# Attention stage of a fused block: the turned stacks of q and k written by transposing DMAs instead of TensorE, with the copies, the loads and PE's order rearranged

## Chip, cores and metric

One core of a Trainium2 chip. The metric is the device time of one execution in microseconds, median of the runs. Engines are named as in the profile: PE is TensorE, DVE VectorE, ACT ScalarE, POOL GpSimd, SP SyncE.

## The reference

Input x is 8 sequences of 512 tokens with 128 channels in float32. Three layers follow one another:

```python
x = x + 0.5 * ffn(layernorm(x))     # top-1 router over 16 experts, 128 -> 512 -> 128, gelu, capacity 320
x = x + attn(layernorm(x))
x = x + 0.5 * ffn(layernorm(x))     # the same experts again
# attn: 8 query heads, 4 key/value heads, head size 16, rope on q and k
scores = einsum('bhtd,bhsd->bhts', q, k) * SCALE
qp = einsum('bht3,h3->bht', q[..., :3], head_dirs); kp likewise from k
scores = scores + head_scales[h] * qp[..., :, None] * kp[..., None, :]
allowed = (j <= i) & ((j < 4) | (j >= i - 127))      # window of 128, and 4 sink tokens
out = softmax(where(allowed, scores, -inf)) @ v, then @ Wo
```

## The kernel before

Tokens lie in 32 tiles of 128, four to a sequence ("block" b, tile t = 0..3). The program has five parts: router of the first ffn, its experts, attention with the router of the second ffn woven in, the experts again, and the write-back. The change touches the attention part.

**Stacks.** q and k in float32 are split into three bfloat16 parts whose products add up to float32 accuracy. `bend` (DVE, line 1292) adds the head directions to q and makes `part1` and `rest`; `stack` (line 1308) makes `part2` and copies the parts six times over into `qs` (per tile 128 x 8 heads x 96) and `ks` (128 x 4 x 96): per tile two copies for q (1319, 1320) and two for k (1321, 1322), and per half block two subtractions (1316, 1317). PE turns each head's 128 x 96 into 96 x 128 in PSUM bank b4 (`turn_q` line 687, `turn_k` line 694), ACT copies the result to `qT` and `kT` (1016, 1037). Rows 96 to 107 of `qT` hold the negated row maxima in three parts (`turn_max` line 743, ACT copy 1051) and those of `kT` constant ones, loaded once by DMA (471), so that the turned scores come out with the maximum already subtracted.

**A step.** All engines run a software pipeline of one tile per step; step k = 4b + t works on five tiles at once: scores of c = k+1, stacks of d = k+2, turned scores of k, values of e = k-1, output of f = k-2. PE's order in a step is written out by hand (line 801): `sink_values` (t = 1), `scores`, `sink_scores`, `turn_sinks`, `turn_q`, `turn_sums`, `turned_scores` h = 0, `values` h = 0, `turn_k`, `turned_scores` h = 1, `r_logit` (t = 0) or `r_ranks` (t = 2), `turn_max`, `turn_out`, `values` h = 1, `r_turn` (t = 3), `project`, `a_project` (t = 0, 1), `a_turn` (t = 3). Their lines in the profile: scores 711, turn_q 691, turn_sums 788, turned scores 737 and 740, values 772 and 780, turn_k 697, r_logit 558, r_ranks 566, turn_max 747, turn_out 794, project 799, a_project 683, a_turn 676, sink_values 759.

**What orders the engines.** `scores` and `turned_scores` share the PSUM pair `sc`: the turned scores of half h wait until DVE has taken the maxima of the new scores in that half (`s_maxed`, line 732), and the next scores wait for ACT's exponentials. Each PSUM bank has a `Bank` object: who takes it next waits for the last user's reader. Bank b6 is used by `turn_sums` (read by DVE's `output`, which signals `o_normed`), `turn_max` (read by ACT's copy 1051), `a_turn`, `a_project` (read by ACT's 983 and 984) and `turn_sinks`; b7 by `sink_scores` and `sink_values`, `r_logit`, `r_ranks` (after DVE's `psd`, line 1290) and `project` (read by DVE's `add`, line 1328). `project` needs ACT's copy of what `turn_out` turned (1003).

DVE's step: maxima of c (eight reductions, line 1267), the maximum's split (1273 to 1286), `psd`, `output` of f (1333, 1336), then by t the stacks, means, routing, and last `add` of f. ACT's step: sums copy (991), sinks copy (997), qT copy, exp h = 0 (1024 or 1027), normalise, kT copy, exp h = 1, out copy (1003), normalise (897), maxima copy (1051), psk exp (1057), then at t = 0, 1 the qkv copies (983, 984), at t = 3 `r_copy` and `anT` (1066). POOL's step: `vaug` copy (1492, waits for `pv_ready` of the step's `values`), at t = 1 `arstd` (1437) and the rotation of q and k (435 to 438), and scatters (1447). DVE's `shift` (anbias, 1135) at the start of step t = 2 waits for `arstd`.

**SP** issues all plain transfers: the eight loads of x1, one waiting for the other (517), the eight fills of the second slot table with `fresh` (520), then the writes of finished blocks (524).

Of the kernel before, what the change touches and what calls it, by code (L numbers as in the profile page):

```python
# [17 lines left out]
BF16 = mybir.dt.bfloat16  # L18
# [33 lines left out]
def constants():  # L52
# [46 lines left out]
    rows = np.zeros((MR, KV, T), np.float32)  # L99
    for r in range(MR):  # L100
        rows[r, r // 3] = 1.0
    bf16 = mybir.dt.np(BF16)
    return (np.concatenate(list(tabs.values()), 1), at, np.concatenate(list(tabs16.values()), 1).astype(bf16), ath,
            rows.astype(bf16))
# [46 lines left out]
def macaron(nc, x, Wq, Wk, Wv, Wo, head_scales, head_dirs, gate_w, w1, w2, out):  # L151
    cf, at, ch, ath, kr_ones = constants()
    cf_d = nc.inline_tensor(cf, "tables")
    ch_d = nc.inline_tensor(ch, "tables16")
    ones_d = nc.inline_tensor(kr_ones, "max_rows")
    cf_d, ch_d, ones_d = (a.ap() if hasattr(a, "ap") and callable(a.ap) else a for a in (cf_d, ch_d, ones_d))
# [12 lines left out]
    with ctx:  # L169
# [81 lines left out]
        part1 = sb("part1", [P, TB, H + KV, HD], BF16)  # L251
        part2 = sb("part2", [P, TB, H + KV, HD], BF16)
        rest = sb("rest", [P, TB, H + KV, HD])
        qs = sb("qs", [P, TB, H, KR], BF16)
        ks = sb("ks", [P, TB, KV, KR], BF16)
        qT = sb("qT", [KR + MR, KV, G, TB, P], BF16)
        kT = sb("kT", [KR + MR, KV, TB, P], BF16)
# [21 lines left out]
        b4h = b4[:, :].bitcast(BF16)  # L279
# [63 lines left out]
        q_turned = sem("q_turned")  # L343
        q_copied = sem("q_copied")
        k_turned = sem("k_turned")
        k_copied = sem("k_copied")
# [22 lines left out]
        N_WEIGHTS = 7  # L369
# [74 lines left out]
        def _(sp):  # L444
# [26 lines left out]
            sp.dma_start(kT[KR:KR + MR].rearrange("r k t p -> r k (t p)"), ones_d).then_inc(weights_in, 16)  # L471
# [43 lines left out]
            for b in range(B):  # L515
# [3 lines left out]
            for a in range(PAIRS):  # L519
                sp.dma_start(slots_p[1][a], fresh[:]).then_inc(fresh_out[1], 16)  # L520
            for b in range(B):

                sp.wait_ge(x_added, TB * (b + 1))
                sp.dma_start(out_b[b], xall[:, TB * b:TB * (b + 1), :]).then_inc(out_written, 16)
# [6 lines left out]
        def _(pe):  # L531
# [155 lines left out]
            def turn_q(n, t, bb, b, d):  # L687
                pe.wait_ge(a_stacked, bb * 2 + (t // 2 + 1))
                bank4.take(pe, b, q_copied, lambda b: b * TB + d + 1)
                for h in range(H):  # L690
                    last = turn(b4h[0:KR, P * h:P * (h + 1)], qs[:, t, h, :], identb)  # L691
                last.then_inc(q_turned, 1)

            def turn_k(n, t, b, d):
                bank4.take(pe, b, k_copied, lambda b: b * TB + d + 1)
                for j in range(KV):
                    last = turn(b4h[0:KR, P * j:P * (j + 1)], ks[:, t, j, :], identb)
                last.then_inc(k_turned, 1)

            def scores(n, t):  # L700

                pe.wait_ge(k_copied, n + 1)
# [13 lines left out]
            def sink_scores(t, b):  # L716

                bank7.take(pe, b, ps_diff, lambda b: b * ST + t)
# [3 lines left out]
                for h in range(H):  # L722
                    last = mm(cols[:, h, :], qT[0:KR, h // G, h % G, t, :], kT[0:KR, h // G, 0, 0:SINKS],
                              start=(t > 1 and h == 0), stop=(h == H - 1), skip_group_check=True)
                last.then_inc(sink_ready, 1)

            def turned_scores(n, t, h, more):
# [5 lines left out]
                for jj in range(2):  # L733
# [5 lines left out]
                    for kb in range(lo, 2):  # L739
                        last = mm(bank[:, kb], kT[:, j, t - 1 + kb, :], qT[:, j, :, t, :], start=False, stop=(kb == 1), skip_group_check=True)  # L740
# [9 lines left out]
            def turn_sinks(t, bb, b):  # L750
                pe.wait_ge(ps_exp, bb * ST + t)
                bank6.take(pe, b, ps_copied, lambda b: b * ST + t if t < ST else b * ST)
                turn(b6[0:H * SINKS, 0:P], psk[t % 2][:, :], ident).then_inc(ps_turned, 1)
# [47 lines left out]
            def step(b):  # L801
                for t in range(TB):
# [12 lines left out]
                    if has(d, TILES):  # L815
                        turn_q(d, td, bd, b, t + 2)
# [6 lines left out]
                    if has(d, TILES):  # L823
                        turn_k(d, td, b, t + 2)
# [21 lines left out]
                    if t == 3 and has(b + 3, B):  # L846
                        a_turn(b + 3, b)
                        if isinstance(b, int) and b < -1:

                            warm(2 if b == -3 else 5)  # L850
# [40 lines left out]
        def _(act):  # L891
# [94 lines left out]

            def sums_copy(f):
# [5 lines left out]
            def sinks_copy(e, turned):  # L993
# [3 lines left out]
                nc.scalar.copy(pskT[:, :], b6[0:H * SINKS, 0:P]).then_inc(ps_copied, 1)  # L997
# [7 lines left out]
            def step(b):  # L1005
                for t in range(TB):
# [7 lines left out]
                    if has(d, TILES):  # L1014
                        act.wait_ge(q_turned, d + 1)
                        nc.scalar.copy(qT[0:KR, :, :, td, :].rearrange("r k g q -> r (k g) q"),  # L1016
# [537 lines left out]
```

## Time and profile before

| | |
|---|---|
| three runs | 582.86 us median (580.91 to 588.99) |
| profiled execution | 585.87 us, of it 583.9 us from the first to the last instruction |
| busy | PE 475.6, DVE 349.9, ACT 315.8, POOL 222.2 us |
| attention, from the first scores to the last | 183.6 to 454.2 us |

Each line of the timeline gives start and duration in microseconds, engine, line of the kernel, operation, what it writes and reads, and how often merged; in brackets stands how long the engine had been idle and what released it. The start of the first `scores` instruction (L711) is used as the start of a step.

### The profile page before, as it was taken

The numbers are of one execution on the slowest core, as the hardware profiler recorded it, in microseconds if no ns is written. First come the engines' busy times: TensorE is split into PE (matmuls) and PEld (weight loads), VectorE is DVE, ScalarE is ACT, GpSimd is POOL, SyncE is SP. The second block draws the span as 40 slices with busy tenths as digits, with TensorE's granted clock in tenths as the row PEclk, the third lists the DMA queues.
The fourth block names the chain that finished last, engine by engine and source line by source line (L and its number), as shares of the span: only waits on it lengthen the run. The fifth ranks groups of instructions, "written<-read, shape, count | busy, mean of one in ns | idle before, by whom it ended". The sixth has DMA issues, their size and how long they took to land.

```text
span 583.9 us, 11047 instructions
## 1 busy us (share of the span) xinstructions
PE 475.6 (81%) x3089; PEld 314.7 (54%) x3092; DVE 349.9 (60%) x1848; ACT 315.8 (54%) x627; POOL 222.2 (38%) x267
## 2 busy tenths in 40 slices
PE   4445399999374889999899998999999965999991
PEld 3334177777233546556565565656555542777770
DVE  5656123342239787877979889778867563243420
ACT  5345054444134477676776867768686632444440
POOL 2767303545635050330514417153111451054555
PEclk9999999999877599989999999999999996999997
DMA  8831235554336000000000000000000112455540
GB/s 290 266 119 48 72 113 157 173 179 140 96 90 241 0 2 1 20 1 2 19 6 24 10 12 26 8 24 16 12 22 11 37 46 58 132 159 173 157 128 30
DMA packets 44697, 45.59 MB, mean 78 GB/s; under 512 B 4919, under 2 KB 34000, under 8 KB 44616
## 3 DMA queue, kind: packets, MB, share of 16 engines
q1 hardware_dynamic: 40040, 36.79, 20.6%
q0 software_dynamic: 4608, 8.22, 4.1%
q8 instruction: 22, 0.36, 0.3%
q14 instruction: 27, 0.22, 0.1%
HBM read 29.27 MB, written 19.17 MB: 83 GB/s over the span
## 4 chain that ended last, share of the span: by engine, by line
PE 47%; DVE 28%; issue 9%; DMA 5%; ACT 5%; POOL 4%; SPq 1%; POOLq 0%; DVEq 0%; ACTq 0%
PE sc L603 12%; PE b L613 11%; DVE junk L1267 11%; PE b L772 3%; PE sc L711 2%; POOL slots L1447 2%; DMA slots<-pay,slot_i 2%; PE sc L539 2%; PE b L683 2%; PE b L592 2%; ACT qT L1051 2%; PE b L627 1%; ACT xn L897 1%; PE b L780 1%; PE sc L737 1%
## 5 line engine op out<-in xcount | busy, mean ns | idle before, releaser
L1267 DVE CUSTOM_DVE_ANT_0 junk<-sc,cht 128x256 bf16<-128x256 f32 (+1 forms) x256 | 82.2, 386 | 9.5 <-PE sc L711 7.9
L1447 POOL DMA_INDIRECT slots<-pay,slot_i x64 | 63.6, 994 | 38.0 <-issue 20.7
L948 ACT ACTIVATE hT<-sc 128x320 f32<-128x320 f32 x128 | 56.0, 438 | 37.9 <-PE sc L603 27.0
L1492 POOL COPY vaug<-vall 128x64 f32<-128x64 f32 x32 | 8.5, 269 | 178.1 <-PE b L780 113.3
L603 PE MATMUL sc<-enT,w1s 128*128 128x320 f32 x256 | 74.1, 433 | 0.7 <-DVE enT L1230 0.4
L613 PE MATMUL b<-hT,w2s 128*128 128x320 f32 x256 | 73.8, 433 | 0.0
L1467 POOL DMA_INDIRECT x<-yrow,ytok x40 | 38.9, 973 | 55.0 <-DVE yrow L1240 45.2
L772 PE MATMUL b<-probs,vaug 128*32 128x256 f32 x448 | 59.8, 386 | 0.0
L1467 POOL DMA_INDIRECT out<-yrow,ytok x40 | 39.0, 974 | 54.3 <-DVE yrow L1240 44.6
L1024 ACT ACTIVATE probs<-sc 128x1024 f32<-128x1024 f32 x48 | 49.1, 1023 | 18.3 <-PE sc L740 18.3
L603 PEld LDWEIGHTS sc<-enT,w1s 128*128 128x128 f32 x256 | 47.5, 190 | 20.0 <-issue 2.0
L613 PEld LDWEIGHTS b<-hT,w2s 128*128 128x128 f32 x256 | 47.4, 190 | 17.7
L1222 DVE TENSOR_SCALAR en<-rows 128x128 f32<-128x128 f32 (+1 forms) x80 | 22.3, 365 | 55.3 <-DMA rows<-slots 55.2
L955 ACT COPY yT<-b 128x320 f32<-128x320 f32 x32 | 13.6, 426 | 71.8 <-PE b L613 37.4
L737 PE MATMUL sc<-cht 128*128 128x512 bf16 (+1 forms) x128 | 45.7, 363 | 3.0 <-DVE mx L1267 2.2
L740 PE MATMUL sc<-qT,kT 108*128 108x256 bf16 x224 | 45.8, 277 | 0.0
L1240 DVE SCALAR_TENSOR_TENSOR yrow<-b,rows 128x128 f32<-128x128 f32 x80 | 22.1, 343 | 39.1 <-PE b L627 39.1
L1016 ACT COPY qT<-b 96x1024 bf16<-96x1024 bf16 x32 | 32.2, 1008 | 18.3 <-PE b L691 18.3
L539 PE MATMUL sc<-cht 128*128 128x512 bf16 x40 | 15.3, 536 | 29.2 <-DMA slots<-pay,slot_i 16.8
L897 ACT ACTIVATE xn<-xall,nbias,rstd 128x128 f32<-128x128 f32 x64 | 27.2, 485 | 18.8 <-DVE nbias L1135 18.7
L1051 ACT COPY qT<-b 12x1024 bf16<-12x1024 bf16 x32 | 32.2, 1005 | 2.0 <-PE b L747 1.3
L711 PE MATMUL sc<-kT,qT 96*128 96x256 bf16 (+1 forms) x256 | 32.5, 274 | 0.7 <-ACT kT L1037 0.7
(162 smaller groups left out, 944.0 us busy)
## 6 DMA issues: line engine op xcount, KB each, us to landing
w1s<-in_L_ffn_w SPq DMA_DIRECT2D x32, 256.0 KB, 2.9
w2s<-in_L_ffn_w SPq DMA_DIRECT2D x32, 256.0 KB, 2.8
slots<-fresh SPq DMA_DIRECT2D x16, 330.0 KB, 4.7
rows<-slots SPq DMA_DIRECT2D x16, 330.0 KB, 3.4
xall<-in_L_attn_x SPq DMA_DIRECT2D x8, 256.0 KB, 4.0
xall<-x SPq DMA_DIRECT2D x8, 256.0 KB, 2.8
out<-xall SPq DMA_DIRECT2D x8, 256.0 KB, 2.2
slots<-pay,slot_i POOLq DMA_INDIRECT x64, 2.4
```

The lines of the kernel that those rows point to most:

```text
L603: mm(hid[f], w1s[a][:, P * f:P * (f + 1)], enT[:, :, HALF * a:HALF * (a + 1)], start=True, stop=True).then_inc(e_hid, 1)
L613: last = mm(yps[a], w2s[a][:, f, :], hT[a][:, f, :], start=(f == 0), stop=(f == FC - 1))
L711: last = mm(bank[:, g, lo:2 * P], qT[0:KR, j, g, t, :], kT[0:KR, j, t - 1:t + 1, :] if t else kT[0:KR, j, t, :], start=(g == 0), stop=(g = ...
L737: mm(bank[:, lo:], identb, tab16["turned_window"].rearrange("p (b q) -> p b q", b=2)[:, lo:].unsqueeze(2).to_broadcast([P, 2 - lo, G, P]), ...
L740: last = mm(bank[:, kb], kT[:, j, t - 1 + kb, :], qT[:, j, :, t, :], start=False, stop=(kb == 1), skip_group_check=True)
L772: last = mm(b5[2 * HD * j:2 * HD * (j + 1), 0:G * P], vaug[:, t - 1 + kb, j, :], probs[t % 2][:, j, kb].rearrange("p g q -> p (g q)"), sta ...
L948: nc.scalar.activation(hT[a][:, f, :], hid[f], ACT.Gelu_apprx_tanh).then_inc(e_gelu, 1)
L1024: nc.scalar.activation(probs[t % 2][:, 2 * h:2 * h + 2].rearrange("p j b g q -> p j (b g q)"), sc[h][:], ACT.Exp).then_inc(st_exp, 1)
L1051: nc.scalar.copy(qT[KR:KR + MR, :, :, tc, :].rearrange("r k g q -> r g k q"), b6h[KR:KR + MR, 0:G * P].rearrange("r (g q) -> r g q", g=G). ...
L1267: ins = v.tensor_tensor_reduce(junk[:, H // 2 * h + i, lo:], sc[h][:, i // G, 2 * P * (i % G) + lo:2 * P * (i % G + 1)], tab16["window"][: ...
L1447: gp.indirect_dma_start(out=slots_d[phase], out_offset=bass.IndirectOffsetOnAxis(ap=slot_i[s][:, t:t + 1], axis=0), in_=pay[s][:, t, :], i ...
L1467: gp.indirect_dma_start(out=to, out_offset=bass.IndirectOffsetOnAxis(ap=ytok[u][:, c:c + 1], axis=0), in_=yrow[u][:, c, :], in_offset=None ...
```

## The change

- `turn_q`, `turn_k` and the copies to `qT` and `kT` go. SP issues, per tile, two transposing DMAs: `qs[:, t]` (128 x 1024 bfloat16) to `qT`, `ks[:, t]` (128 x 512) to `kT`. For this each head's 96 columns are padded to 128; POOL fills the padding at the start of the program (zeros, and ones where the maxima's rows need them), and the load of the ones goes.
- The stack copies move: q's two per tile to ACT (`fill_q`, after exp h = 0), k's two per tile to POOL (`fill_k`, first in its step). DVE keeps `part1`, `rest`, `part2` and the two subtractions. `part1` and `part2` have two buffers.
- The keys of the four sink tokens are copied on ACT to `kS` once per block (t = 3).
- SP's loads of x1 after the third, the fills of the slot table and the writes of out are issued between the transposing DMAs.
- PE's order: `a_turn`, `a_project` go from the end of the step to behind `turned_scores` h = 1 and `r_logit` or `r_ranks`; `turn_out` goes behind `values` h = 1, `turn_max` to the end of the step. `turn_sinks` goes from bank b6 to b4. ACT's qkv, anT and r_copy copies stand ahead of the maxima copy accordingly.

```diff
-        part1 = sb("part1", [P, TB, H + KV, HD], BF16)
+        part1 = [sb(f"part1_{i}", [P, TB, H + KV, HD], BF16) for i in range(2)]
...
-        qs = sb("qs", [P, TB, H, KR], BF16)
+        qs = sb("qs", [P, TB, H, P], BF16)
+        ks = sb("ks", [P, TB, KV, P], BF16)
+        qT = sb("qT", [P, KV, G, TB, P], BF16)
+        kT = sb("kT", [P, KV, TB, P], BF16)
...
@@ sync
+            def turn_q(d, b, t):
+                sp.wait_ge(a_stacked, b * 2 + t // 2 + 1)
+                sp.wait_ge(q_filled, d + 1)
+                wait(sp, q_in, d * 16)
+                wait(sp, st_ready, (d - 3) * 2)
+                sp.dma_start_transpose(qT[:, :, :, t, :].rearrange("r k g q -> r (k g) q"), qs[:, t].rearrange("p h c -> p (h c)")).then_inc(q_in, 16)
+            def turn_k(d, b, t):
+                sp.wait_ge(k_filled, d + 1)
+                if t == 0:
+                    wait(sp, k_sink, b)
+                wait(sp, k_in, d * 16)
+                wait(sp, st_ready, (d - 2) * 2)
+                sp.dma_start_transpose(kT[:, :, t, :], ks[:, t].rearrange("p h c -> p (h c)")).then_inc(k_in, 16)
+            for b in range(3):
+                load_x1(b)
+            sp.wait_ge(padded, 2)
+            for b in range(-1, B):
+                for t in range(TB):
+                    d = b * TB + t + 2
+                    if has(d, TILES):
+                        turn_q(d, d // TB, d % TB)
+                        turn_k(d, d // TB, d % TB)
+                    if t == 2 and has(b + 4, B):
+                        load_x1(b + 4)
+                    if b in (0, 1):
+                        sp.dma_start(slots_p[1][b * TB + t], fresh[:]).then_inc(fresh_out[1], 16)
+                    if t == 3 and has(b - 1, B):
+                        sp.wait_ge(x_added, b * TB)
+                        sp.dma_start(out_b[b - 1], tiles((b - 1) * TB, TB)).then_inc(out_written, 16)
@@ tensor
             def scores(n, t):
-                pe.wait_ge(k_copied, n + 1)
+                wait_apart(pe, q_in, n * 16 + 16)
+                wait_apart(pe, k_in, n * 16 + 16)
...
-                bank6.take(pe, b, ps_copied, lambda b: b * ST + t if t < ST else b * ST)
+                bank4.take(pe, b, ps_copied, lambda b: b * ST + t if t < ST else b * ST)
...
-                    if has(d, TILES):
-                        turn_q(d, td, bd, b, t + 2)
...
-                    if has(d, TILES):
-                        turn_k(d, td, b, t + 2)
...
-                    if has(c, TILES):
-                        turn_max(c, b, t + 1)
+                    if t == 3 and has(b + 3, B):
+                        a_turn(b + 3, b)
...
+                    if t < 2 and has(b + 2, B):
+                        a_project(b + 2, b, t)
...
+                    if has(e, TILES):
+                        values(e, te, 1, be)
                     if has(f, TILES):
                         turn_out(f, b, t - 2)
-                    if has(e, TILES):
-                        values(e, te, 1, be)
                     if t == 3 and has(b - 1, B):
                         r_turn(b - 1 + B, b, lambda i: i - 1 + B, bank4, b4, (b - 1 + B) * TB)
                     if has(f, TILES):
                         project(f, b, t - 2)
...
+                    if has(c, TILES):
+                        turn_max(c, b, t + 1)
@@ scalar
+            def fill_q(bb, t):
+                act.wait_ge(a_parted, bb + 1)
+                wait(act, q_in, ((bb - 1) * TB + t + 1) * 16)
+                nc.scalar.copy(q5[:, t, :, 0:3, :], part1[bb % 2][:, t, 0:H].unsqueeze(2).to_broadcast([P, H, 3, HD]))
+                nc.scalar.copy(q5[:, t, :, 3:5, :], part2[bb % 2][:, t, 0:H].unsqueeze(2).to_broadcast([P, H, 2, HD])).then_inc(q_filled, 1)
...
+                        if h == 0 and has(k + TB, TILES):
+                            fill_q(b + 1, t)
+                        if h == 0 and t == 3 and has(b + 1, B):
+                            wait_apart(act, k_in, (b + 1) * (16 * TB) + 16)
+                            wait_apart(act, sink_ready, (b + 1) * ST)
+                            nc.scalar.copy(kS[:], kT[0:KR, :, 0, 0:SINKS]).then_inc(k_sink, 1)
@@ gpsimd
+            gp.memset(qs[:].rearrange("p t h c -> p (t h c)"), 0.0).then_inc(padded, 1)
+            link(gp.memset(ks[:].rearrange("p t h c -> p (t h c)"), 0.0))
...
+            def fill_k(bb, t):
+                pool.wait_ge(a_parted, bb + 1)
+                wait(pool, k_in, ((bb - 1) * TB + t + 1) * 16)
+                gp.tensor_copy(k5[:, t, :, 1:6:2, :], part1[bb % 2][:, t, H:].unsqueeze(2).to_broadcast([P, KV, 3, HD]))
+                gp.tensor_copy(k5[:, t, :, 0:5:4, :], part2[bb % 2][:, t, H:].unsqueeze(2).to_broadcast([P, KV, 2, HD])).then_inc(k_filled, 1)
```

## Rows read from the trace of the kernel before

**Rows 1.** Busy time of each engine in one stretch of attention (windows)

```profile
290.00:330.00 40.00, 37.17 (x320) 23.81 (x318) 35.20 (x202) 30.57 (x58) 14.78 (x20) 1.00 0.05 15
```

**Rows 2.** PE's timeline, one block of four steps and the next step's start

```profile
291.27 0.61 PE L711 MATMUL sc<-kT,qT 96*128 96x128 bf16 x8
...
299.90 1.04 PE L711 MATMUL sc<-kT,qT 96*128 96x256 bf16 x8
...
301.11 0.61 PE L691 MATMUL b<-cht,qs 128*96 128x128 bf16 x8
301.71 0.41 PE L788 MATMUL b<-cft,ou 128*128 128x128 f32 x2
302.15 0.27 PE L737 MATMUL sc<-cht 128*128 128x256 bf16 x1
...
304.78 1.04 PE L558 MATMUL b<-gwT,xnT 128*128 128x16 f32 x8 [0.23 <-DVE psd L1290]
...
305.95 0.33 PE L794 MATMUL b<-cft,on 128*128 128x128 f32 x1
...
309.46 1.05 PE L711 MATMUL sc<-kT,qT 96*128 96x256 bf16 x8
...
314.78 0.27 PE L747 MATMUL b<-cht,nm 128*12 128x128 bf16 x2 [0.24 <-DVE on L1336]
...
316.93 1.10 PE L683 MATMUL b<-wqkv,anT 128*128 128x256 f32 x4 [0.63 <-ACT qT L1051]
317.87 1.04 PE L711 MATMUL sc<-kT,qT 96*128 96x256 bf16 x8
...
324.08 0.19 PE L566 MATMUL b<-onehot,cht 128*128 128x64 bf16 x1 [0.71 <-DVE psd L1290]
...
326.93 0.61 PE L711 MATMUL sc<-kT,qT 96*128 96x128 bf16 x8
```

**Rows 3.** DVE's timeline in the same block: first of eight maxima, and output

```profile
300.54 0.42 DVE L1267 CUSTOM_DVE_ANT_0 junk<-sc,cht 128x256 bf16<-128x256 f32 x1 [0.85 <-PE sc L711]
...
314.34 0.29 DVE L1336 TENSOR_TENSOR on<-b,rden 128x128 f32<-128x128 f32 x1
```

**Rows 4.** Groups of instructions by line and form, 250 to 450 us

```profile
L1016 ACT COPY qT<-b 96x1024 bf16<-96x1024 bf16 x23 | 23.2, 1008 | 9.2 <-PE b L691 9.2
L1051 ACT COPY qT<-b 12x1024 bf16<-12x1024 bf16 x23 | 23.1, 1005 | 0.6
...
L1037 ACT COPY kT<-b 96x512 bf16<-96x512 bf16 x23 | 13.2, 572 | 5.1 <-PE b L697 5.1
...
L697 PE MATMUL b<-cht,ks 128*96 128x128 bf16 x90 | 9.6, 228 | 0.0
```

**Rows 5.** ACT's timeline: out copies at t = 0 and t = 2, normalise behind

```profile
306.32 0.27 ACT L1003 COPY oT<-b 128x128 f32<-128x128 f32 x1 [1.11 <-PE b L794]
...
325.25 0.88 ACT L897 ACTIVATE an<-xall,anbias,arstd 128x128 f32<-128x128 f32 x2
```

**Rows 6.** All engines' timeline, a later block without `a_project`: from project to sink_values

```profile
445.55 0.49 PE L799 MATMUL b<-wo,oT 128*128 128x128 f32 x2
...
446.42 0.40 PE L759 MATMUL b<-vaug,cft 4*32 4x128 f32 x2 [0.38 <-DVE xall L1328]
```

**Rows 7.** POOL's timeline at the end of step t = 1

```profile
316.42 1.20 POOL L1437 TENSOR_TENSOR arstd<-aveps,nhalf 128x4 f32<-128x4 f32 x1
```

**Rows 8.** DMA: queue, packets, MB, share of 16 engines; one issue with KB, us to landing

```profile
q1 hardware_dynamic: 40040, 36.79, 20.6%
...
out<-xall SPq DMA_DIRECT2D x8, 256.0 KB, 2.2
```

**Rows 9.** POOL's timeline at the start of the program

```profile
1.52 0.31 POOL L1433 MEMSET vaug<- 128x256 f32 x1
...
16.38 1.17 POOL L1447 DMA_INDIRECT slots<-pay,slot_i  x1 [5.36 <-DMA slots<-fresh]
```

More of the change, by code:

```diff
@@ L98, in constants @@
         o += c
-    rows = np.zeros((MR, KV, T), np.float32)
-    for r in range(MR):
-        rows[r, r // 3] = 1.0
     bf16 = mybir.dt.np(BF16)
     return (np.concatenate(list(tabs.values()), 1), at, np.concatenate(list(tabs16.values()), 1).astype(bf16), ath,
-            rows.astype(bf16))
+            )
 class Count:
@@ L514, in _, with load_x1 @@
                 sp.wait_ge(e_scattered[u], 16 * PC * PAIRS // 2)
-            for b in range(B):
+            def load_x1(b):
                 wait(sp, x1_in, 16 * b)
                 sp.dma_start(xall[:, TB * b:TB * (b + 1), :], x1_b[b]).then_inc(x1_in, 16)
[L519 to L524, printed above, removed]
+            def turn_q(d, b, t):
[27 more added lines that the diff above has]
+                        sp.dma_start(out_b[b - 1], tiles((b - 1) * TB, TB)).then_inc(out_written, 16)
+            sp.wait_ge(x_added, TILES)
+            sp.dma_start(out_b[B - 1], tiles((B - 1) * TB, TB)).then_inc(out_written, 16)
             experts(1)
@@ L739, in turned_scores @@
                     for kb in range(lo, 2):
-                        last = mm(bank[:, kb], kT[:, j, t - 1 + kb, :], qT[:, j, :, t, :], start=False, stop=(kb == 1), skip_group_check=True)
+                        last = mm(bank[:, kb], kT[0:KR + MR, j, t - 1 + kb, :], qT[0:KR + MR, j, :, t, :], start=False, stop=(kb == 1), skip_group_check=True)
                 last.then_inc(st_ready, 1)
@@ L840, in step @@
                         project(f, b, t - 2)
-                    if t < 2 and has(b + 2, B):
-                        a_project(b + 2, b, t)
-                        if t == 1 and isinstance(b, int) and b == -2:
-                            warm(5)
[L846 to L850, printed above, removed]
+                    if has(c, TILES):
+                        turn_max(c, b, t + 1)
             def closing():
@@ L1034, in step @@
                             normalise((b - 1) * TB, xn, rstd[0], nbias, r_xn, (0, 1))
-                        if h == 0 and has(d, TILES):
-                            act.wait_ge(k_turned, d + 1)
-                            nc.scalar.copy(kT[0:KR, :, td, :], b4h[0:KR, 0:KV * P].rearrange("r (k q) -> r k q", k=KV)).then_inc(k_copied, 1)
+                        if h == 0 and has(k + TB, TILES):
[4 more added lines that the diff above has]
+                            nc.scalar.copy(kS[:], kT[0:KR, :, 0, 0:SINKS]).then_inc(k_sink, 1)
+                    if t == 3 and has(b + 3, B):
+                        act.wait_ge(a_turned, b + 4)
+                        wait(act, a_qkv, (b + 3) * 2)
+                        nc.scalar.copy(anT[:].rearrange("p t c -> p (t c)"), b6[:, :]).then_inc(a_xnT, 1)
+                    if t < 2 and has(b + 2, B):
+                        qkv_copy(b + 2, t)
                     if has(f, TILES):
@@ L1057, in step @@
                             nc.scalar.activation(psk[tc % 2][:, :], psd[:].rearrange("p h s -> p (h s)"), ACT.Exp).then_inc(ps_exp, 1)
-                    if t < 2 and has(b + 2, B):
-                        qkv_copy(b + 2, t)
-                    if t == 3 and has(b - 1, B):
-                        r_copy(b - 1 + B)
-                    if t == 3 and has(b + 3, B):
-                        act.wait_ge(a_turned, b + 4)
-                        wait(act, a_qkv, (b + 3) * 2)
-                        nc.scalar.copy(anT[:].rearrange("p t c -> p (t c)"), b6[:, :]).then_inc(a_xnT, 1)
                     if t == 0 and has(b - 2, B):
@@ L1433, in _ @@
             gp.memset(vaug[:, :, :, HD:2 * HD], 1.0)
+            gp.memset(qs[:].rearrange("p t h c -> p (t h c)"), 0.0).then_inc(padded, 1)
+            link(gp.memset(ks[:].rearrange("p t h c -> p (t h c)"), 0.0))
+            for j in range(KV):
+                ins = gp.memset(ks[:, :, j, KR + 3 * j:KR + 3 * j + 3], 1.0)
+            ins.then_inc(padded, 1)
             def rstds(g, ve, r, var, done):
@@ L1487, in step @@
                     d = k + 2
+                    if has(k + TB, TILES):
+                        fill_k(b + 1, t)
                     if has(d, TILES):
```

85 lines of the change are left out of this document (37 added, 48 removed).

## Prediction

> **What bounds the kernel now.** I read the page's slices and the windows first, to see which stage the change touches and what is busy there. In attention PE is busy 37.2 of 40 us and DVE 35.2, at a granted clock of 1.00 (2.4 GHz); ACT has 30.6 and POOL 14.8 [rows 1]. By that, PE looks like the bound and less PE work like a gain. So next comes PE's own timeline, to see where in a step PE works and where it is held. The steps of one block start at 291.27 (t = 3), 299.90 (t = 0), 309.46 (t = 1), 317.87 (t = 2) and 326.93: 8.63, 9.56, 8.41 and 9.06 us, 35.66 per block [rows 2]. The blocks around it repeat this period, so one block can stand for all. The third view is DVE's timeline: the reader is to see that DVE starts its eight maxima 0.64 us after the scores begin (300.54 against 299.90), each 0.35 us behind the last [rows 3], so the first half is released after four, at some 2.2 us. And PE starts the turned scores exactly there: 302.15 - 299.90 = 2.25 us [rows 2]. What PE does between scores and turned scores fills a wait for DVE. Three more places in the step are gates of DVE's as well: `r_logit` (waits for psd), `turn_max` (waits for output), `r_ranks` (psd again, 0.71 us idle) [rows 2]. In t = 0, 1, 2 the pacemaker is the chain scores, maxima, split, psd, output; PE's queue only fills it.
>
> **What goes.** Per tile PE loses eight turns of q, 0.60 us from 301.11 to the next instruction at 301.71 [rows 2], and four of k, some 0.26 us in the queue (0.228 each for itself, overlapping [rows 4]): 0.86 us, 27.5 us over 32 tiles. ACT loses copies of 1.008 and 0.572 us [rows 4] per tile. The q turns stand ahead of the 2.25 us gate: without them PE reaches the turned scores at about 1.65 us and waits. Worth 0.1 us, since the scores and maxima stay. The k turns stand behind it, 0.26 us earlier, but at t = 0 and t = 2 PE then waits for psd, at t = 1 for output, at the same time as before. So what remains of 0.86 us is next to nothing at t = 0, 1, 2 and some 0.3 at t = 3, where the maxima are short. DVE loses its stack copies, but at t = 0 and 1 these lie behind output and ahead of `add`, which waits for PE's project anyway: nothing. I take 0 for all of it but the terms below.
>
> **What the new order adds, step by step.** *turn_out to project.* Between them stands ACT's copy: turn_out starts at 305.95, the copy at 306.32 for 0.27 [rows 2, 5], so project can start 0.7 us after turn_out. Before, `values` h = 1 filled this. Now project follows directly; turn_out itself takes 0.33, so PE idles 0.4 us. This holds at t = 0, 1, 2 (at t = 3 `r_turn` stands between).
>
> t = 0: r_logit starts at 4.88 as before, all pieces behind it are the same: plus 0.4. Then `sink_values` needs bank b7, which project has and `add` frees: where no `a_project` stands between, sink_values starts 446.42 - 445.55 = 0.87 us after project [rows 6]. Before, a_project (0.94 us) hid that; now only project and turn_max do, 0.52 us: plus 0.35. Sum +0.75.
>
> t = 1: turn_max waited for `output` (bank b6) until 314.78, 0.15 behind its end at 314.63 [rows 2, 3]. Now a_project takes b6 there and waits for the same. From there on PE no longer loses the 0.63 us that a_project waited for ACT's maxima copy [rows 2], but gets the 0.4: -0.2.
>
> t = 2: r_ranks starts at 6.2 as before, then +0.4. And POOL: at t = 1 `vaug` waits for `values` h = 1, now behind a_project (0.94 us) where turn_max and turn_out stood (0.46), so 0.48 later; `arstd` behind it took until 317.62, 0.25 ahead of the next step [rows 7], and DVE's anbias and maxima wait for it. It now ends some 0.45 after that start; with anbias of up to 0.7 the maxima start 0.55 later, and the gates with them. Sum +0.95.
>
> t = 3: turn_out of t = 2 now comes after the values, so ACT does out copy, two normalisations (0.88 [rows 5]), maxima copy (1.005 [rows 4]), psk exp and sums copy one after the other, past the start of the step: sums ready at about 2.0 us instead of 0.9, the turned scores at 2.35 instead of 1.5: +0.85. In the step ACT carries `fill_q` instead of the kT copy, and kS: exp h = 1, anT and the last two normalisations shift, and r_turn, project wait for them: +0.4. Sum +1.25.
>
> Together 0.75 - 0.2 + 0.95 + 1.25 = 2.75 us per block. Four of the eight blocks have all the parts; the first and the last three lack loads, projections or normalisations, for which I take half: 4 x 2.75 + 4 x 1.4 = 16.6, say 17 us.
>
> **Costs without a row of their own.** *fill_q* copies 384 and 256 bfloat16 per partition; nearest is ACT's copy of 512 in 0.572 us, of 128 in 0.27 [rows 4, 5]: between 0.5 and 1.0 us a tile, taken 0.8. It lies inside the loss of qT's and kT's copies; if it were 0.5 the t = 3 term falls by 0.3 per block, 2 us in all. *fill_k* on POOL, 0.4 to 1.2 us, lies in its idle 25 us of 40: 0, if it isn't behind the rotation; k's stack is needed two steps later. *Padding*: 6144 elements per partition before the first `rstd` of the router. A memset of 256 float32 took 0.31 [rows 9], so at an equal rate 7.4 us, and 0.6 of the 1.2 ns for each if two bfloat16 go at once; `rstd` then ends up to 3.5 us later, the scatters behind it wait for the slot fills until 16.38 anyway with 1.8 us slack: 0 to 3, taken 1. *Loads and fills in the steps*: the DMA engines move 15 GB/s in attention [rows 1]; 0.
>
> *The transposing DMAs.* 256 and 128 KB per tile on one queue. As plain transfers they would land in 2.2 us or less [rows 8], and SP's gates let each start more than a step before its use, so 5 us for both is free. The condition is that the pair takes under a step, 8.9 us. The bound above is by packets: 40040 packets took 20.6% of 16 x 583.9 us, 48 ns each on an engine [rows 8]. In pieces of 256 bytes the pair is 1536 packets, 4.6 us: hidden. In pieces of 32 bytes it is 12,288 packets, 37 us. I take 5, as the nearer row in size is the plain transfer, and keep the other end. The Trainium skill bears on this. "DMA: Bandwidth & Descriptors", section "Latency and other measured facts", gives 261 GB/s for such a transfer, 1.5 us a pair by estimate, which would hide like my value; "VectorE: DVE Perf Modes", section "The three transpose paths", gives 1309 ns for one 128 x 128 turn by DMA, and twelve in a row are 15.7 us by estimate, which would not. No run here shows either.
>
> **The sum.** Profiled execution 585.87, plus 17, plus 1: 604. That execution lay 3.0 above the median of 582.86; against the median 601 us.
>
> **Rivals.** *PE's work counts in full.* If DVE's gates gave way, for example because without its stack copies DVE started earlier and b6 and b7 came free in time, the 0.86 us per tile would be gained: 582.86 - 27.5 = 555. For it speaks PE's 93% [rows 1], against it the 2.25 us at which DVE, not the q turns, lets PE go [rows 2]. A half of it gives 569. *It balances.* The 0.26 us of the k turns and ACT's lighter load fill the new gaps, the arstd and sums chains have slack I don't see: 583, 575 to 593. *The transfers are the bound.* If the pair takes 12 us, between the two packet sizes, each tile costs 12 - 8.9 = 3.1 us more: 583 + 99 = 682; it decides from 8.9 us on, earlier in the first eight steps, where each also carries a slot fill of 330 KB, and PE would show waits ahead of L711's successor. Each us above costs 32. By the Trainium skill's figure for one turn, above, it would be 583 + 32 x 6.8 = 800 us by estimate.
>
> **How the numbers follow.** The forecast, 592 to 615, has 0.43; PE's work in full or half (553 to 571) 0.13; balance 0.23; transfers 0.21. The range leaves out the whole-gain rival and half of the transfers' case: 571 to 660. The forecast's own range is 590 to 615. A measurement here tells about 2% from no change, 571.2 and 594.5 us. Faster 0.13; same: balance and the lower edge of the forecast, 0.26; slower 0.61.
>
> **What would show it.** Right: block period 38 us or so instead of 35.66; the turned scores still start about 2.25 us after the scores at t = 0 and 1, now with a wait for DVE's maxima of half a microsecond where none stood; project waits 0.4 us for ACT's out copy; sink_values waits for add; a_project at t = 1 waits for output; PE busy below 34 of 40 us. Wrong: a period under 35, turned scores starting before 2 us, or waits of scores for the transposing DMAs, or a shift of the experts' stages of more than 3 us at the start.

## The result and the profile after

| | before | after |
|---|---|---|
| median of the runs, us | 585.52 (580.91 to 588.99, 10 runs) | 617.94 (613.24 to 619.57, 10 runs) |
| ratio | | 1.0551 [1.0511, 1.0592] |
| profiled execution, us | 585.87 | 618.51, span 616.6 |
| mean granted clock of TensorE | 0.946 | 0.899 |

The change makes the kernel 32 us slower. Slower was forecast, with 601 us, 3.1% over the median of that time; it became 5.5%, and 617.94 us lies above the forecast's range, which ends at 615. Of all the executions told of here one, the 611.22 us of e11, counts as one in a slower state. The windows of the kernel after show first the 40 us ahead of the stretch of [rows 1], then that stretch itself, and then parts of it, cut where the clock changes. After the width stand the busy times of PE, weight loads, DVE, ACT and POOL, the granted clock, and the DMA share.

```profile
250.00:290.00 40.00, 34.84 (x230) 19.58 (x230) 28.37 (x145) 23.85 (x51) 11.28 (x23) 0.87 0.30 62
290.00:330.00 40.00, 33.83 (x226) 19.05 (x225) 28.51 (x150) 23.85 (x51) 12.32 (x24) 0.87 0.27 57
...
298.00:301.60 3.60, 3.60 (x16) 1.63 (x16) 3.22 (x18) 1.26 (x3) 0.00 (x0) 0.57 0.02 5
301.60:319.00 17.40, 14.99 (x116) 9.30 (x114) 10.12 (x49) 10.98 (x26) 3.72 (x8) 0.98 0.26 54
319.00:325.50 6.50, 6.38 (x22) 3.19 (x22) 5.05 (x30) 2.82 (x5) 0.00 (x0) 0.54 0.00 1
```

PE is busy 33.8 us of 40 instead of 37.2, as forecast. But its clock was 1.00 in [rows 1] and is 0.87 here, and the last three rows show that this mean is made of two levels: near 1.00, and for 3.6 and 6.5 us near a half (1.2 GHz). In those stretches PE is busy nearly all the time (3.60 of 3.60 and 6.38 of 6.50 us), so its slowness has little idle time to hide in. PE's timeline of the same block shows where they begin, and answers to [rows 2]; the start of L731 is the start of a step:

```profile
298.00 0.69 PE L810 MATMUL b<-cft,ou 128*128 128x128 f32 x2 [1.10 <-ACT ou L1016]
298.48 0.63 PE L759 MATMUL sc<-cht 128*128 128x512 bf16 x1
...
301.69 0.39 PE L759 MATMUL sc<-cht 128*128 128x512 bf16 x1
...
306.89 1.05 PE L731 MATMUL sc<-kT,qT 96*128 96x256 bf16 x8
...
308.62 0.44 PE L810 MATMUL b<-cft,ou 128*128 128x128 f32 x2 [0.35 <-ACT ou L1016]
309.15 0.27 PE L759 MATMUL sc<-cht 128*128 128x256 bf16 x1
...
316.01 0.49 PE L821 MATMUL b<-wo,oT 128*128 128x128 f32 x2 [0.36 <-ACT oT L1028]
316.88 0.40 PE L781 MATMUL b<-vaug,cft 4*32 4x128 f32 x2 [0.18 <-DVE xall L1347]
317.22 1.05 PE L731 MATMUL sc<-kT,qT 96*128 96x256 bf16 x8
319.12 0.69 PE L810 MATMUL b<-cft,ou 128*128 128x128 f32 x2 [0.67 <-ACT ou L1016]
319.60 0.63 PE L759 MATMUL sc<-cht 128*128 128x512 bf16 x1
...
327.40 1.05 PE L731 MATMUL sc<-kT,qT 96*128 96x256 bf16 x8
```

The same matmul of 512 columns takes 0.63 us at 298.48 and 319.60 and 0.39 at 301.69. Ahead of both slow stretches PE stood, 1.10 and 0.67 us, at the turns for the sums (`turn_sums`, L810), waiting for ACT's copy of the sums. The steps of this block begin at 296.17, 306.89, 317.22, 327.40 and 337.25:

| step | before | forecast | after | after, with 10 spare matmuls at t = 3 (e11) |
|---|---|---|---|---|
| t = 3 | 8.63 | 9.88 | 10.72 | 9.27 |
| t = 0 | 9.56 | 10.31 | 10.33 | 10.32 |
| t = 1 | 8.41 | 8.21 | 10.18 | 8.24 |
| t = 2 | 9.06 | 10.01 | 9.85 | 9.83 |
| block | 35.66 | 38.41 | 41.08 | 37.66 |

The last column is an experiment's and is told below; it stands here because it splits the miss. Two steps came as forecast. The two others hold the two slow stretches, and are 0.84 and 1.97 us over the forecast. The pieces of t = 0 are there too: `r_logit` starts 4.89 us into the step (311.78; 4.88 was forecast), and `sink_values` (316.88) 0.87 us after `project` (316.01), as forecast.

The chains that the forecast named are in the waits of PE, 250 to 450 us (us in total, times, longest):

```profile
PE b L810 <- ACT ou L1016: 12.8, 20, 1.1
PE b L821 <- ACT oT L1028: 5.5, 15, 0.5
```

The first is the sums chain, the second `project`, which waits 0.36 us for ACT's copy just after `turn_out` (0.4 was forecast). The wait for DVE's maxima has not gone from the kernel either: at t = 2, where `arstd` is late as forecast, PE still meets it.

```profile
330.07 0.38 PE L759 MATMUL sc<-cht 128*128 128x512 bf16 x1 [0.42 <-DVE mx L1291]
```

ACT's timeline across the start of the step at 296.17 shows the queue behind the t = 3 term, out copy, normalise, maxima copy, psk exp and sums copy in a row:

```profile
295.22 0.27 ACT L1028 COPY oT<-b 128x128 f32<-128x128 f32 x1 [1.75 <-PE b L816]
295.39 0.88 ACT L915 ACTIVATE an<-xall,anbias,arstd 128x128 f32<-128x128 f32 x2
296.29 1.00 ACT L1084 COPY qT<-b 12x1024 bf16<-12x1024 bf16 x1
297.32 0.23 ACT L1090 ACTIVATE psk<-psd 128x32 f32<-128x32 f32 x1
297.57 0.37 ACT L1016 COPY ou<-b 128x256 f32<-128x256 f32 x1
```

The transposing DMAs: issues with their count and us to landing, and the queue's packets, MB and share, against [rows 8]:

```profile
qT<-qs SPq DMA_TRANSPOSE x32, 3.2
kT<-ks SPq DMA_TRANSPOSE x32, 2.4
```

```profile
q1 hardware_dynamic: 91216, 49.33, 30.9%
```

The 51,176 packets more are 1,599 per tile, near the case of 256-byte pieces (1,536). The pair lands well inside a step. PE waits for it only where attention begins, 3.1 us for the first one; the first scores start at 184.48 us instead of 183.62.

### The profile page after: what moved, and what is told of

The parts are those of the page before. It is cut to its first block, busy times and chain, and to the rows that moved or that the text cites. A ratio compares the mean times of both kernels' runs of the same rounds, so it can differ in the third digit from the quotient of the medians.

```text
span 616.6 us, 10444 instructions
## 1 busy us (share of the span) xinstructions
PE 482.7 (78%) x2705; PEld 298.6 (48%) x2708; DVE 336.0 (54%) x1720; ACT 291.3 (47%) x635; POOL 244.4 (40%) x337
## 4 chain that ended last, share of the span: by engine, by line
PE 60%; DVE 15%; issue 9%; ACT 6%; POOL 5%; DMA 3%; POOLq 0%; SPq 0%; ACTq 0%; DVEq 0%
PE sc L635 11%; PE b L645 11%; PE b L794 8%; DVE junk L1291 7%; PE sc L759 5%; PE sc L762 4%; PE b L715 3%; PE b L802 2%; POOL slots L1472 2%; DMA slots<-pay,slot_i 2%; PE sc L571 2%; PE b L821 2%; PE b L624 2%; PE b L810 2%; PE b L659 1%
## 5 line engine op out<-in xcount | busy, mean ns | idle before, releaser
L794 PE MATMUL b<-probs,vaug 128*32 128x256 f32 x448 | 67.2, 424 | 0.0
L759 PE MATMUL sc<-cht 128*128 128x512 bf16 (+1 forms) x128 | 54.6, 432 | 7.6 <-DVE mx L1291 6.9
L762 PE MATMUL sc<-qT,kT 108*128 108x256 bf16 x224 | 54.9, 325 | 0.0
L1347 DVE TENSOR_TENSOR xall<-b,xall 128x128 f32<-128x128 f32 x32 | 9.3, 290 | 68.0 <-PE b L821 67.9
L731 PE MATMUL sc<-kT,qT 96*128 96x256 bf16 (+1 forms) x256 | 33.0, 277 | 3.1 <-DMA kT<-ks 3.1
```

Source lines behind the costliest of these rows:

```text
L731: last = mm(bank[:, g, lo:2 * P], qT[0:KR, j, g, t, :], kT[0:KR, j, t - 1:t + 1, :] if t else kT[0:KR, j, t, :], start=(g == 0), stop=(g = ...
L759: mm(bank[:, lo:], identb, tab16["turned_window"].rearrange("p (b q) -> p b q", b=2)[:, lo:].unsqueeze(2).to_broadcast([P, 2 - lo, G, P]), ...
L762: last = mm(bank[:, kb], kT[0:KR + MR, j, t - 1 + kb, :], qT[0:KR + MR, j, :, t, :], start=False, stop=(kb == 1), skip_group_check=True)
L794: last = mm(b5[2 * HD * j:2 * HD * (j + 1), 0:G * P], vaug[:, t - 1 + kb, j, :], probs[t % 2][:, j, kb].rearrange("p g q -> p (g q)"), sta ...
```

## The experiments

Each was run beside the kernel before on the same chip; its medians were 584.55 us (17 runs) for e1 to e4, 585.55 (11) for e5 to e7, 585.18 (7) for e8 to e11. The three groups had three chips, so across groups the difference from the kernel before is the better measure. "Block" is the time from the step t = 3 to the next one, between 280 and 370 us.

**e1_fill.** Spare matmuls where PE stands.

```diff
+                    if has(f, TILES):
+                        for _ in range((0, 6, 4, 10)[t]):
+                            mm(b4[:, 256:512], identb, cht[:, 0:256], start=True, stop=True)
                     if has(e, TILES) and te:
                         turn_sinks(te, be, b)
```

> The changed kernel, with spare matmuls (identity times a table, into an unread half of bank b4) where PE now waits before turn_sums: 6 at t = 1, 4 at t = 2, 10 at t = 3, each some 0.11 us at 2.4 GHz, so that they fit in the waits of 0.67, 0.46 and 1.10 us seen there. Nothing else moves. Theory A, that about 14 of the 32 us lost are the granted clock of 0.54 to 0.57 in the stretches that follow these waits: the clock stays at 1.00 there, the block period falls from 41.1 to about 39 us, the time to 600 to 608 us. Rival B, that the clock falls for another reason (the transfers, or PE's lower load as a whole) and the loss is the order of work and the transfers alone: 616 to 622 us.

600.42 us (600.12 to 608.48), ratio 1.0312 [1.0231, 1.0392], block 37.67 us. More work on PE makes the kernel 17.5 us quicker (16.6 when each is taken from the kernel before beside it). The time is in theory A's range; the block came lower than its 39. Windows of this kernel:

```profile
290.00:330.00 40.00, 35.12 (x270) 21.12 (x270) 31.66 (x170) 25.85 (x55) 15.99 (x28) 1.00 0.32 69
```

The clock is 1.00, and the block is 0.74 us under the forecast one. So the new order and the moved copies cost 2.0 us per block (37.67 - 35.66) by themselves, and the clock 3.4 (41.08 - 37.67) on top. That it is the clock and not the order is shown by the sign: nothing but PE work was added.

**e2_old_order.** The changed kernel with PE's order of before, and ACT's qkv, `r_copy` and anT copies behind the maxima copy, as before (ACT's part is not shown here).

```diff
+                        turn_max(c, b, t + 1)
+                        turn_out(f, b, t - 2)
                         values(e, te, 1, be)
-                        turn_out(f, b, t - 2)
...
                         project(f, b, t - 2)
-                        turn_max(c, b, t + 1)
+                        a_project(b + 2, b, t)
...
+                        a_turn(b + 3, b)
```

> The changed kernel, but PE's order in a step and the order of ACT's copies are those of before (turn_max, turn_out, values h = 1, r_turn, project, a_project, a_turn; ACT's qkv, r_copy and anT copies behind the maxima copy). Transposing transfers, moved copies and SP's loads stay. Theory A (the order of work brings the waits, the waits bring the low clock): block period 34.5 to 36 us, time 575 to 590 us, so no worse than before. Rival B (the transfers or the copies on ACT and GpSimd cost the time, whatever the order): 605 to 620 us.

589.19 us (587.15 to 591.93), ratio 1.0087 [1.0057, 1.0116], block 36.0. That is the upper end of theory A's range, and a little slower than the kernel before, which the theory had left out. Nearly all of the loss is the order's. And the 0.86 us of PE work per tile that the transfers took over shows nowhere as a gain. PE's timeline at t = 0, and its waits for the maxima from 250 to 450 us:

```profile
300.11 1.04 PE L731 MATMUL sc<-kT,qT 96*128 96x256 bf16 x8
...
302.36 0.27 PE L759 MATMUL sc<-cht 128*128 128x256 bf16 x1 [0.66 <-DVE mx L1292]
```

```profile
PE sc L759 <- DVE mx L1292: 11.3, 21, 0.8
```

The turned scores start 2.25 us after the scores, to the hundredth as in [rows 2]; where the q turns stood there is now a wait of 0.66. The rows of the kernel before alone could not show this: there the q turns and then the sums' turns filled PE until 302.12 us, and the fourth maximum was done at 302.01. But at t = 1 its timeline already had the wait:

```profile
311.72 0.38 PE L737 MATMUL sc<-cht 128*128 128x512 bf16 x1 [0.32 <-DVE mx L1267]
```

**e3_before_transfers.** The kernel before, and per step two transposing DMAs of the same size between spare tiles.

```diff
+                    wait(sp, st_ready, (d - 1) * 2)
+                    sp.dma_start_transpose(kT2[:], ks2[:, :]).then_inc(k2_in, 16)
+                    sp.dma_start_transpose(qT2[:], qs2[:, :]).then_inc(q2_in, 16)
```

> The kernel before, to which SP adds in every step of attention two transposing transfers of the same size and with the same gate (the turned scores of the tile before), between spare tiles that nobody else reads. It prices the transfers in flight beside the unchanged work. Theory A: they cost at most 3 us of 583 to 586, since the queue is idle and they touch no engine. Rival B (they slow the engines' access to SBUF or POOL's scatters): 5 to 20 us more, with engine instructions in attention longer than before.

583.98 us (582.04 to 586.29), ratio 0.9993 [0.9968, 1.0018].

```profile
290.00:330.00 40.00, 37.15 (x322) 23.75 (x322) 35.17 (x203) 30.31 (x57) 14.78 (x20) 1.00 0.32 66
```

DMA share 0.32 instead of 0.05, and every engine's busy time within 0.3 us of [rows 1]. Here the transfers take nothing from the engines.

**e4_out_early.** The changed kernel with `turn_out` ahead of `values` h = 1.

```diff
+                        turn_out(f, b, t - 2)
                         values(e, te, 1, be)
-                        turn_out(f, b, t - 2)
```

> The changed kernel with one move undone: turn_out stands ahead of values h = 1 again, turn_max stays last, a_turn and a_project stay where the change put them. Theory A: PE's wait of 0.35 us for ACT's out copy goes in every step, and at the end of t = 2 ACT's two normalisations no longer stand between values and the maxima copy, so the sums copy at t = 3 is ready 0.8 us earlier: 1.5 to 2.5 us per block at full clock and, if the clock holds after it, up to 4: 588 to 606 us. If only the 0.35 us count: 607 to 611 us.

591.28 us (590.57 to 598.49), ratio 1.0148 [1.0073, 1.0223]; steps of 8.84, 9.76, 8.77 and 9.87 us, block 37.24. One instruction's place is worth some 27 us. Of the 3.84 us per block, 1.88 are gained at t = 3, 0.57 at t = 0, 1.41 at t = 1 and nothing at t = 2. PE's wait of 0.35 us for ACT's out copy goes at t = 0, 2 and 3, but at t = 2 the wait for the maxima grows from 0.42 to 0.73 us. The low stretch at t = 3, which cost 1.45 (10.72 against 9.27 in e11), goes, and the one at t = 1 is shorter. The sums did not come earlier at t = 3, as theory A had it: PE still stands there. PE's timeline at t = 3 and t = 1:

```profile
290.52 0.44 PE L810 MATMUL b<-cft,ou 128*128 128x128 f32 x2 [1.08 <-ACT ou L1016]
...
309.21 0.54 PE L810 MATMUL b<-cft,ou 128*128 128x128 f32 x2 [0.67 <-ACT ou L1016]
```

The windows of the steps t = 3, t = 0 and t = 1:

```profile
288.70:297.50 8.80, 7.57 (x58) 4.42 (x56) 6.78 (x36) 6.96 (x16) 2.30 (x5) 1.00 0.53 57
297.50:307.30 9.80, 8.70 (x69) 5.43 (x67) 6.81 (x38) 5.01 (x12) 1.56 (x5) 1.00 0.26 54
307.30:316.00 8.70, 7.73 (x48) 4.07 (x47) 6.63 (x38) 5.26 (x12) 2.10 (x5) 0.80 0.10 24
```

The gap at t = 3 is there as in the changed kernel, 1.08 us against 1.10, and this time the clock stays at 1.00 behind it; only t = 1 is slow, at 0.80. So a gap of a given length is not enough to bring the clock down. The changed kernel shows it too: at t = 2 PE stands 1.03 us for psd, and the values behind it run at full clock.

```profile
334.10 0.19 PE L598 MATMUL b<-onehot,cht 128*128 128x64 bf16 x1 [1.03 <-DVE psd L1314]
...
334.31 1.06 PE L794 MATMUL b<-probs,vaug 128*32 128x256 f32 x8
```

**e5_gates_filled.** A third order, found by hand, to fill the places where PE stands with work that is there anyway. ACT's copies are put in a matching order, which is not shown here.

```diff
+                        values(e, te, 0, be)
                         turned_scores(k, t, 0, has(c, TILES))
-                        values(e, te, 0, be)
                         turned_scores(k, t, 1, has(c, TILES))
+                        values(e, te, 1, be)
+                        a_project(b + 2, b, t)
...
+                        turn_out(f, b, t - 2)
...
-                        a_turn(b + 3, b)
-                        a_project(b + 2, b, t)
-                        values(e, te, 1, be)
-                        turn_out(f, b, t - 2)
+                        r_logit(b - 2 + B, b, lambda i: i - 2 + B, bank7, b7)
+                        a_turn(b + 3, b)
...
                         project(f, b, t - 2)
```

> The changed kernel with TensorE's stream and ScalarE's stream in a third order: values of head 0 stand ahead of the turned scores of head 0, then turned scores of heads 0 and 1, values of head 1, a_project, r_ranks, turn_out, the maxima's turns of t=2, r_logit, a_turn, r_turn, project, the other maxima's turns; the turned q fill moves ahead of head 0's exponentials. Theory: the changed kernel loses time because TensorE stands at sums and at the output with nothing to do, first directly (about 2.0 us per block of four steps) and then through the lower granted clock (about 3.4 us per block). With work in those places a block of four steps takes 33.3 us by hand (9.25, 7.9, 7.9, 8.3), against 35.7 before and 41.1 after: about 569 us if the clock holds at 1.00, at most 582. Rival: the chain of ScalarE and VectorE (scores, exponentials, maxima) sets the period by itself, and the order of TensorE only decides which wait shows: 582 to 595 us.

596.86 us (596.13 to 600.86), ratio 1.02 [1.0159, 1.0241]. Both theories were too low. Steps of 10.32 (t = 3), 10.00, 9.14 and 7.99, block 37.45. By its timeline the gap at t = 3 stays, and the order opens new ones at t = 0:

```profile
288.48 0.69 PE L810 MATMUL b<-cft,ou 128*128 128x128 f32 x2 [1.19 <-ACT ou L1018]
289.09 1.92 PE L794 MATMUL b<-probs,vaug 128*32 128x256 f32 x8
...
305.38 0.46 PE L821 MATMUL b<-wo,oT 128*128 128x128 f32 x2 [0.67 <-DVE ldiff L1177]
306.54 0.40 PE L781 MATMUL b<-vaug,cft 4*32 4x128 f32 x2 [0.50 <-DVE xall L1350]
```

At t = 3 the scores have half the columns, the sums are not copied yet, and the values behind them take 1.92 us at the low clock instead of 1.06. Only t = 2 came near the plan (7.99 us, 9.06 in the kernel before).

**e6_before_ninth and e7_old_order_ninth.** One spare reduction on DVE, in the kernel before and in e2.

```diff
+                    if h == 0:
+                        v.tensor_tensor_reduce(junk9[:, lo:], sc[0][:, 0, lo:2 * P], tab16["window"][:, lo:],
+                                               scale=1.0, scalar=MASKED, op0=ALU.add, op1=ALU.max, accum_out=mx9[:, 0:1])
```

> The kernel before with one spare reduction of VectorE at the head of the maxima of each step (0.35 us at full width, 0.21 us for the narrow tiles), into a spare column; the result is unchanged. Theory: VectorE sets the pace of the maxima on which the next step's scores wait, so each step grows by most of the reduction: 1.1 to 1.3 us per block, 592 to 595 us. Rival: TensorE is the bound, busy 37 of 40 us in the attention stretch, and VectorE's 35 of 40 has room: within 3 us of the kernel before.

> The changed kernel with TensorE's order of before (as e2_old_order) and the same spare reduction. TensorE has here 0.86 us per step less to do, and e2_old_order took 589.2 us. Theory: VectorE's maxima set the pace, so the spare reduction adds its whole length: 597 to 600 us. Rival: the reduction disappears in the time that TensorE was freed of: at most 591 us.

593.37 us (591.44 to 594.93), ratio 1.014 [1.0094, 1.0187], block 36.81; and 597.67 us (596.17 to 600.25), ratio 1.0204 [1.0153, 1.0256], 8.5 us over e2 (7.5 when each is taken from the kernel before beside it). 1.26 us of DVE work per block gives 1.15 us of block in the kernel before. Both came as the theory had it: even with PE busy 37 of 40 us, the maxima set the pace.

**e8_before_six and e9_old_order_six.** The opposite: two of the eight maxima left out (and q scaled down, so that no exponential overflows).

```diff
-            v.tensor_scalar(wqkv[:, 0:D], wqkv[:, 0:D], SCALE, None, ALU.mult)
+            v.tensor_scalar(wqkv[:, 0:D], wqkv[:, 0:D], SCALE / 32, None, ALU.mult)
+            v.memset(mx[:, :], 0.0)
...
-                    for i in range(H // 2):
+                    for i in range(H // 2 - 1):
```

> The kernel before with the maxima of two heads left out (one reduction in each half of a step, 0.35 us each at full width; their columns hold zero) and q scaled down by 32, so that exponentials need no maximum: the output is not the attention's. VectorE has 2.5 us per block less to do. Theory: in the kernel before TensorE waits for the maxima only 1.9 us in 200, so it becomes the bound at once, and little is won: 578 to 583 us. Rival: VectorE alone sets the pace here, and its whole saving shows: 565 to 570 us.

> The changed kernel with TensorE's order of before (e2_old_order, 589.2 us), with the same two maxima left out and the same scaling of q. Theory: TensorE waits there for the maxima 11.3 us in 200, so what the transfers took off TensorE is paid out as soon as VectorE is lighter: 570 to 576 us, below e8_before_six by at least 4 us. Rival: another chain (ScalarE's exponentials, the sums) takes the place of the maxima: 582 us or more, not below e8_before_six.

570.32 us (569.13 to 572.65), ratio 0.9741 [0.9689, 0.9794], block 33.9; and 574.09 us (572.42 to 574.53), ratio 0.9804 [0.975, 0.9858], block 34.2. My theory for the pair falls, though e9 is inside its own range. The lighter DVE gives the kernel before 15 us, not 2 to 7, and the one whose PE has less to do stays behind it instead of 4 us ahead. Windows of e8 and of e9:

```profile
290.00:330.00 40.00, 38.11 (x334) 25.15 (x333) 32.49 (x167) 32.47 (x62) 14.77 (x20) 1.00 0.05 15
```

```profile
290.00:330.00 40.00, 35.30 (x273) 21.27 (x273) 31.17 (x150) 28.58 (x62) 18.19 (x30) 1.00 0.41 72
```

PE, busy 37.17 of 40 us in [rows 1], went to 38.11: its share had shown how much of the waiting was filled, not that it was the bound. In e9 it is busy 35.3 us, yet the block is no shorter; its waits in 250 to 450 us are now

```profile
PE sc L759 <- DVE mx L1294: 4.1, 12, 0.5
PE b L598 <- DVE psd L1317: 3.5, 4, 1.1
PE b L715 <- ACT qT L1076: 2.5, 4, 0.6
```

small ones at many gates. Which of them is the last one I did not separate.

**e10_gates_filler and e11_fill_t3.** e5 with spare matmuls, `(0, 2, 4, 10)[t]`, and the changed kernel with them at t = 3 alone, `(0, 0, 0, 10)[t]`, both at the place of e1.

> e5_gates_filled (596.9 us) with spare matmuls of 0.11 us each ahead of the turns for the sums: 10 at t=3, where TensorE stood 1.19 us and its clock then fell for the next 2 us, 4 at t=2 and 2 at t=1. Theory: the low clock at t=3 follows that standing and goes with it (1.3 us per block, some 10 us in all), while the low stretch at 311 us, behind gaps at t=0 where nothing is filled, stays: 584 to 590 us. Rival: the clock falls for another reason (the total of work, or a part of the chip that no order of the stream changes): 594 us or more.

> The changed kernel (617.9 us) with spare matmuls at one place alone, the 10 ahead of the turns for the sums at t=3 (e1_fill had them at t=1 and t=2 too, and took 600.4 us). Theory: the low clock is local, each low stretch belongs to the gap in front of it: the stretch behind t=3's gap (298 to 302 us) goes, the one in t=1 (319 to 325.5 us) stays: 606 to 612 us. Rival: the clock goes by the block as a whole, and the one fill is enough or worth nothing: 600 to 603, or 616 and more.

e11: 604.7 us (600.06 to 611.22), ratio 1.0373 [1.0293, 1.0452]; without the 611.22 the median is 604.0. That lies between the ranges of theory and rival, so the trace has to decide. The profiled execution, the quickest of the four, has a block of 37.66 and a clock of 1.00 from 290 to 410 us. Its timeline at t = 1 has the same gap as the kernel after:

```profile
314.11 0.44 PE L810 MATMUL b<-cft,ou 128*128 128x128 f32 x2 [0.67 <-ACT ou L1019]
```

and 0.44 us behind it where the changed kernel had 0.69. So the theory that each low stretch belongs to the gap in front of it falls: the stretch at t = 1 goes with the gap at t = 3, two steps earlier. In the three other executions, which have no trace and a lower mean clock, some of it may have stayed. e10: 593.19 us (586.16 to 594.69), ratio 1.011 [1.0022, 1.0199], between the theory's 584 to 590 and the rival's 594. The low stretch at t = 3 went (10.32 to 8.99 us), but the one around the start of t = 1 grew, from some 4 us to 7. Windows of e10, by step:

```profile
292.80:303.00 10.20, 8.75 (x69) 5.55 (x67) 6.60 (x38) 5.43 (x12) 2.43 (x7) 0.98 0.27 57
303.00:313.10 10.10, 9.30 (x50) 5.04 (x49) 6.65 (x38) 4.87 (x12) 2.39 (x4) 0.69 0.10 22
```

It begins behind gaps of 0.67 and 0.50 us that e5 has too, but there the clock held on: the scores right behind them (L731, x8) took 1.05 us in e5 and take 1.89 here. PE is busy 37.1 us of 40 here, in e11 34.0, with a full clock. So neither the last gap (e4 too) nor PE's busy share tells by itself whether the clock falls. What does is left open. None of these orders beats the kernel before; e3 equals it.

## Why the prediction was right in its direction and wrong in size

- **"PE's queue only fills" the chain of the maxima.** Right, the most important step. Removing 0.86 us of PE per tile gained nothing (e2, 1.0087), one reduction more cost 7.8 us (e6), two fewer gained 15 (e8).
- **The new order's terms.** t = 0 (+0.75 forecast, +0.77 measured) and t = 2 (+0.95, +0.79) held as they stand. t = 1 (-0.2) held where the clock did: -0.17 in e11. The t = 3 term (+1.25) was too large by 0.6 (+0.64 in e11). Its two parts, in e11: the turned scores start 2.10 us after the scores (1.51 before, 2.35 forecast; the 2.31 of the changed kernel holds turns at the low clock), so +0.59 instead of +0.85; and from there to the next step it takes 7.17 us (7.12 before), so +0.05 instead of +0.4.

```profile
292.61 0.62 PE L731 MATMUL sc<-kT,qT 96*128 96x128 bf16 x8
...
294.71 0.38 PE L759 MATMUL sc<-cht 128*128 128x512 bf16 x1
```

- **The step that failed** is that each term was a sum of before's durations, taken at before's clock of 1.00 [rows 1]. I wrote that PE would be busy below 34 of 40 us and stand at new gates, and gave the granted clock no term. It fell to a half for two stretches per block, which costs 41.08 - 37.66 = 3.4 us per block, and 17.5 us in the whole kernel (617.9 against 600.4 in e1). Without it the kernel lies at 600.4 us (e1), close to the 601 forecast. Part of that closeness is luck: the full block came 0.74 us under its forecast, and the 601 was counted from a median of 582.86, while 584.55 stood beside e1. What made up for it elsewhere in the kernel I did not separate.
- **A second miss, of place.** I forecast waits of half a microsecond for DVE's maxima at t = 0 and t = 1, "where none stood", though at t = 1 one of 0.32 us stood there before. In the changed kernel PE's wait there is for the sums (0.35 and 0.67 us at L810), as ACT copies them late in all steps, not at t = 3 alone. At t = 0 and 1 the waits for the maxima show only with the old order (e2). The end of the gate is the same at full clock (2.26 us after the scores at t = 0, and at t = 1 in e11), so it cost nothing in the sum, but the standing at t = 1 came from it.
- **The transfers.** I took 5 us a pair. 3.2 and 2.4 us were measured to landing, and e3 prices the pair at nothing. Of the Trainium skill's two pages that the prediction named, "DMA: Bandwidth & Descriptors", section "Latency and other measured facts" (261 GB/s), led to the right end, a pair that hides, though 256 KB would take 1.0 us by estimate from it: 3.2 us are 82 GB/s with the start included. By the 1309 ns of "VectorE: DVE Perf Modes", section "The three transpose paths", eight turns would be 10.5 us by estimate; here eight in one DMA landed in 3.2 us, so the figure does not add up head by head.
- **Small costs.** `fill_q` takes 0.50 + 0.40 us (0.8 taken). The padding's memsets at the start take 3.52 and 1.83 us and shift the experts by 0.4 us (1 taken):

```profile
1.76 3.52 POOL L1454 MEMSET qs<- 128x4096 bf16 x1
5.21 1.83 POOL L1455 MEMSET ks<- 128x2048 bf16 x1
```

By blocks the loss divides so: 35.66, plus 0.34 for loads, copies and their places (e2), plus 1.66 for the order of PE and of ACT's copies at full clock (e11 less e2), plus 3.42 for the clock, is 41.08. These are differences between one kernel and the next, so they add up by themselves; what they show is the share of each. What in PE's work brings the clock down stays open.

## What to carry to other kernels

A high busy share of one engine doesn't make it the bound. Look at what releases its critical instruction, and test it with one spare instruction on the engine suspected of setting the pace: cheap to build, and it answered here at once. When work leaves TensorE, or its stream gets new places to stand, price the clock too: compare the duration of one and the same matmul before and after, and fill the gaps with spare matmuls before judging the rest of the change. That the filling works has to be seen in the trace: in e10 one low stretch went and another grew.

## What the runs showed of the hardware that I had not expected

The granted clock reacts beyond the next instructions: in e11's profiled execution ten spare matmuls of 0.11 us, once in four steps, removed a low stretch of 6.5 us that began 21 us later. In e4 a gap of 1.08 us at the same place as in the changed kernel left the clock alone. And the versions near this edge vary more from run to run: e10 from 586 to 595 us, e1 from 600 to 608, the kernel before beside e10 from 582 to 588. The mean granted clock of each execution goes with its time: in e10 0.925 at 586.2 us and 0.906 to 0.912 at 592.7 to 594.7; in e1 0.925 to 0.942 at 600.1 to 600.6 and 0.909 at 608.5; in e11 0.934, 0.927 and 0.919 at 600.1, 604.0 and 605.4. Which stretches were slow in the executions without a trace is not shown.
